# Query, key and value from two-part float32r operands, the patch bias as three bf16 rows, attention and experts in one block

**Profile.** One profiled execution on the slowest core, in us unless ns is written; L12 is line 12 of the kernel. 1 busy time (PEld: TensorE's weight loads), 2 busy tenths in 40 slices (PEclk: granted clock), 3 DMA queues, 4 the chain that ended last, 5 costly groups with the idle time before them and its releaser, 6 DMA issues. The chain is left out here.

```text
span 1293.5 us, 22968 instructions
## 1 busy us (share of the span) xinstructions
PE 1194.3 (92%) x7336; PEld 1075.4 (83%) x7336; DVE 921.2 (71%) x1346; ACT 529.3 (41%) x1614; POOL 872.8 (67%) x849
## 2 busy tenths in 40 slices
PE   5879999999999999999999987159999999999996
PEld 4668888888888888888888876159999999999995
DVE  2699999999999999999999995134444444444441
ACT  0434445444544454444544442123433343334331
POOL 1166789889898998988889898524444445444542
PEclk9989999999999999999999998669999999999998
DMA  9584020220211202112020000448777777777770
GB/s 293 213 142 165 1 96 24 92 99 14 99 47 68 99 13 99 59 56 99 14 101 14 13 16 14 159 160 264 228 258 250 262 241 256 251 256 245 253 255 11
DMA packets 71998, 171.36 MB, mean 132 GB/s; under 512 B 23727, under 2 KB 45468, under 8 KB 67314
## 3 DMA queue, kind: packets, MB, share of 16 engines
q1 hardware_dynamic: 62034, 150.85, 35.9%
q0 software_dynamic: 9888, 19.54, 4.4%
HBM read 142.42 MB, written 31.68 MB: 135 GB/s over the span
## 5 line engine op out<-in xcount | busy, mean ns | idle before, releaser
L739 POOL TENSOR_TENSOR at_av_prod<-at_weight,at_qv 128x1536 f32<-128x1536 f32 x196 | 438.8, 2259 | 64.2 <-PE at_p_yT L481 63.0
L568 DVE TENSOR_TENSOR at_qk_prod<-at_qv,at_p_k 128x2304 f32<-128x2304 f32 x98 | 250.0, 2551 | 25.6 <-ACT at_qv L540 20.1
L604 DVE TENSOR_REDUCE at_score<-at_qk_prod 128x288 f32<-128x2304 f32 x98 | 249.3, 2544 | 0.1
L926 POOL DMA_INDIRECT out<-experts_y_out,experts_token x108 | 109.6, 1015 | 182.4 <-DVE experts_y_out L973 180.3
L992 ACT ACTIVATE experts_hT<-experts_p_he,w 128x384 f32<-128x384 f32 x216 | 125.7, 582 | 230.8 <-PE experts_p_he L1018 225.0
L426 PE MATMUL at_p_h<-WT,x_sb 128*128 128x196 f32 x1176 | 217.1, 335 | 2.9 <-ACT at_unread L521 2.2
L1031 PE MATMUL experts_p_oe<-w,experts_hT 128*128 128x192 f32 x1296 | 216.6, 326 | 0.0
L481 PE MATMUL at_p_yT<-ident,at_av_prod 128*128 128x128 f32 x1764 | 212.1, 275 | 3.4 <-POOL at_av_prod L739 3.4
L1031 PEld LDWEIGHTS experts_p_oe<-w,experts_hT 128*128 128x128 f32 x1296 | 209.8, 190 | 0.0
L481 PEld LDWEIGHTS at_p_yT<-ident,at_av_prod 128*128 128x128 f32 x1764 | 201.7, 142 | 6.0 <-POOL at_av_prod L739 3.8
L1018 PE MATMUL experts_p_he<-experts_xn_part,w_part 128*128 128x384 f32 x1080 | 200.3, 343 | 1.8 <-DVE experts_xn_part L961 1.8
(11 more groups left out here) (126 smaller groups left out, 1428.5 us busy)
## 6 DMA issues: line engine op xcount, KB each, us to landing
w_part<-w_part SPq DMA_DIRECT2D x36, 1536.0 KB, 6.6
x_sb<-xT SPq DMA_DIRECT2D x84, 448.0 KB, 6.2
w<-w_rows SPq DMA_DIRECT2D x36, 675.0 KB, 3.9
experts_x_in<-rows SPq DMA_DIRECT2D x36, 288.0 KB, 3.3
experts_x_in<-rows SPq DMA_DIRECT2D x36, 103.5 KB, 3.0
w_part<-at_w_high SPq DMA_DIRECT2D x4, 768.0 KB, 4.9
w_part<-w SPq DMA_DIRECT2D x4, 768.0 KB, 6.8
w_rows<-w SPq DMA_DIRECT2D x4, 576.0 KB, 13.8
```

The costliest lines, as they stand in the source:

```text
L568: nc.vector.tensor_tensor(qk_prod[:].rearrange("p (h k f) -> p h k f", h=HEADS, k=HEADS), q.broadcast_to([128, HEADS, HEADS, DV]), k.broad ...
L604: nc.vector.reduce_sum(score[t.parity][:, t.two * HEADS:(t.two + 1) * HEADS] .rearrange("p h k s -> p (h k s)"), qk_prod[:].rearrange("p ( ...
L739: last = nc.gpsimd.tensor_tensor(piece.rearrange("p (k h d) -> p k h d", k=HEADS, h=h1 - h0), w[:, :, h0:h1].broadcast_to(shape), v.unsque ...
L926: nc.gpsimd.indirect_dma_start(out, bass.IndirectOffsetOnAxis(ap=token[u][:, i:i + 1], axis=0), y_out[u][:, i, :], None, bounds_check=N - ...
```

**Old kernel.**

| what | value |
|---|---|
| time, median of 3 runs | 1294.1 us (1293.87 to 1294.1) |
| the profiled execution's own time | 1295.7 us |
| its span | 1293.5 us |
| TensorE (PE) busy | 1194.3 us, 92% |
| its weight loads (PEld) busy | 1075.4 us, 83% |
| VectorE (DVE) busy | 921.2 us, 71% |
| ScalarE (ACT) busy | 529.3 us, 41% |
| GpSimd (POOL) busy | 872.8 us, 67% |

**Reference program.**

```python
tokens = jnp.einsum('npd,hd->nph', patches, W) + b           # 768 -> 192
...
qkv = x @ W_attn.T                                           # x: layer norm of tokens; 192 -> 576
q, k, v = jnp.split(qkv, 3, axis=-1)
q = q.reshape(B, N, H, 2, hd)
k = k.reshape(B, N, H, 2, hd)
v = v.reshape(B, N, H, 2 * hd)
...
y = (o1 - lam_full * o2) * (1.0 - LAMBDA_INIT)
return y.reshape(B, N, H * 2 * hd) @ W_out.T
...
expert = jnp.argmax(p_experts, axis=-1).reshape(-1)
h = jax.nn.gelu(jnp.einsum('tc,ech->eth', xt, w1) + b1[:, None, :], approximate=False)
out_all = jnp.einsum('eth,ehc->etc', h, w2) + b2[:, None, :]
out = jnp.take_along_axis(out_all, expert[None, :, None], axis=0)[0]
```

**Modification.** Query, key and value are made as the experts' first product already is: rows and weights are split into an upper part (the low 12 bits masked or rounded off) and the remainder, both float32r, and five products of parts are summed. The weights are split once, on VectorE and ScalarE ahead of the attention loop. The rows are split on the way: the transposed row goes to PSUM, ScalarE copies it out as float32r (the upper part), TensorE subtracts that copy from the PSUM by a product with the negated identity, and ScalarE copies the remainder. The 64 rows above 128 are laid out twice, so that upper and lower part fill one operand. The columns of the weights are reordered to query, half of key, value, half of key, in two halves of 288 columns, one PSUM bank each, where before query and value had one and key another. The bias is split into three bf16 rows and added by one bf16 product. On TensorE the sum of pieces and the rank product move ahead of query, key and value; on ScalarE the normed rows move to the step before (XN_AT). Two splits of expert weights move from steps 6 and 7 to 10 and 11. `attend` and `experts` share one block without a barrier between them; SyncE waits for the scatters, loads the first two tiles of rows, and only then the second tile's weights.

The diff, cut to its core, with the indentation of before; blocks that are only moved are left out:

```diff
+QKV_PIECES = ((0, 0, QKV_HALF), (QKV_HALF, QKV_HALF + KD, D), (QKV_HALF + D, QKV_HALF, KD))
+QKV_JOBS = ((0, 0, 0), (1, 0, 0), (0, 0, 1), (0, 1, 2), (1, 1, 2))
...
-        LOADS = 16 * 17
+        LOADS = 16 * 16
...
-        nc.vector.tensor_copy(c["bias"][:, D:DG], p_fold[0:1, at:at + E]).then_inc(made, 1)
+        nc.vector.tensor_copy(bias[:, D:DG], p_fold[0:KD, at:at + E]).then_inc(bias_step, 1)
+        dve.wait_ge(bias_zero, 1)
+        dve.wait_ge(bias_step, 1)
+        nc.vector.tensor_copy(c["bias"][0:1, :], bias[0:1, :]).then_inc(made, 1)
+        nc.vector.tensor_copy(piece[0][:], bias[:]).then_inc(bias_step, 1)
+        dve.wait_ge(bias_step, 2)
+        nc.vector.tensor_tensor(less[0][:], bias[:], piece[0][:], ALU.subtract).then_inc(bias_step, 1)
+        dve.wait_ge(bias_step, 3)
+        nc.vector.tensor_copy(c["bias"][32:33, :], less[0][32:33, :]).then_inc(made, 1)
...
-    SPLIT_IN = {4: (0, 1), 6: (2,), 7: (3,)}
+    SPLIT_IN = {4: (0, 1), 10: (2,), 11: (3,)}
+    XN_AT = 2
...
-        p_xT = ps("p_xT", [KD, ND, 256])
-        p_qv = ps("p_qv", [128, 512])
-        p_k = ps("p_k", [128, 512])
+        p_xT = ps("p_xT", [128, 2, 256])
+        p_qkv = ps("p_qkv", [128, 2, 512])
...
             def _(sp):
-                for j in range(2):
-                    expert = expert_of(sp, c, j)
-                    load_part(sp, c, dram, j, expert)
-                    load_w2(sp, c, dram, j, expert)
+                expert = expert_of(sp, c, 0)
+                load_part(sp, c, dram, 0, expert)
+                load_w2(sp, c, dram, 0, expert)
...
             def _(pe):
+                    t = At(i, u, NORM_AT)
+                    if t.there:
+                        pe.wait_ge(xn_done, t.tile + 1)
+                        wait(pe, low_copied, 2 * t.tile)
+                        for k in range(2):
+                            mm = nc.tensor.matmul(p_xT[:, 0, k * 128:(k + 1) * 128], xn[t.two][:, k * 128:(k + 1) * 128],
+                                                  c["ident"][:], is_transpose=True, start=k == 0, stop=False,
+                                                  skip_group_check=True)
+                        mm.then_inc(xt_done, 1)
                     t = At(i, u, PATCH_AT)
...
                     t = At(i, u, NORM_AT)
                     if t.there:
-                        pe.wait_ge(xn_done, t.tile + 1)
-                        wait(pe, xt_copied, t.tile)
-                        for k in range(ND):
-                            mm = nc.tensor.transpose(p_xT[:, k, 0:128], xn[t.two][:, k * KD:(k + 1) * KD], c["ident"][:])
-                        mm.then_inc(xt_done, 1)
+                        pe.wait_ge(xt_copied, t.tile + 1)
+                        nc.tensor.matmul(p_xT[:, 0, :].rearrange("p (x n) -> p x n", x=2), c["neg_ident"][:], xT[:, 0:3:2, :],
+                                         start=False, stop=True, skip_group_check=True).then_inc(less_xt_done, 1)
...
                     t = At(i, u, QKV_AT)
                     if t.there:
-                        pe.wait_ge(xt_copied, t.tile + 1)
+                        pe.wait_ge(low_copied, 2 * (t.tile + 1))
                         wait(pe, qkv_copied, t.tile)
-                        for k in range(ND):
-                            nc.tensor.matmul(p_qv[:, 0:2 * D].rearrange("p (x f) -> p x f", x=2), xT[:, k, :],
-                                             c["WqkvT"][:, k, :].rearrange("p (x f) -> p x f", x=3)[:, 0:3:2, :],
-                                             start=k == 0, stop=k == ND - 1)
                         wait(pe, qk_done, t.tile)
-                        for k in range(ND):
-                            mm = nc.tensor.matmul(p_k[:, 0:D], xT[:, k, :], c["WqkvT"][:, k, D:2 * D],
-                                                  start=k == 0, stop=k == ND - 1)
+                        for n, (wp, k, xp) in enumerate(QKV_JOBS):
+                            for half in range(2):
+                                mm = nc.tensor.matmul(p_qkv[:, half, 0:QKV_HALF], xT[:, xp, :],
+                                                      w_qkv[wp][:, k, half * QKV_HALF:(half + 1) * QKV_HALF],
+                                                      start=n == 0, stop=n == len(QKV_JOBS) - 1)
                         mm.then_inc(qkv_done, 1)
...
             def _(act):
-                        nc.scalar.copy(xT[:], p_xT[:, :, 0:128]).then_inc(xt_copied, 1)
+                        nc.scalar.copy(xT[:, 0:3:2, :], p_xT[:, 0, :].rearrange("p (x n) -> p x n", x=2)).then_inc(xt_copied, 1)
...
+                        act.wait_ge(less_xt_done, t.tile + 1)
+                        nc.scalar.copy(xT[:, 1, :], p_xT[:, 0, 0:128]).then_inc(low_copied, 1)
+                        nc.scalar.copy(xT[KB:128, 2, :], p_xT[KB:128, 0, 128:256]).then_inc(low_copied, 1)
...
-                        nc.scalar.activation(xn[t.two][:], h0_sb[t.u][:, 0:D], ACT.Identity, bias=shift[:, t.one],
-                                             scale=rstd[:, t.one]).then_inc(xn_done, 1)
+                        nc.scalar.activation(xn[t.two][:, 0:128], h0_sb[t.u][:, 0:128], ACT.Identity, bias=shift[:, t.one],
+                                             scale=rstd[:, t.one])
+                        nc.scalar.activation(xn[t.two][:, 128:D + KB].rearrange("p (x f) -> p x f", x=2),
+                                             h0_sb[t.u][:, 128:D].unsqueeze(1).broadcast_to([128, 2, KB]), ACT.Identity,
+                                             bias=shift[:, t.one], scale=rstd[:, t.one]).then_inc(xn_done, 1)
...
             def _(dve):
-                        k = p_k[:, 0:D].rearrange("p (h f) -> p h f", h=HEADS).unsqueeze(1)
+                        k = p_qkv[:, :, D:QKV_HALF].unsqueeze(1).broadcast_to([128, HEADS, 2, KD])
...
+                dve.wait_ge(c["qkv_loaded"], 48)
+                for at, was, n in QKV_PIECES:
+                    nc.vector.tensor_scalar(w_qkv_upper[:, :, at:at + n].bitcast(I32),
+                                            c["Wqkv"][:, :, was:was + n].bitcast(I32), UPPER, None,
+                                            ALU.bitwise_and).then_inc(qkv_masked, 1)
+                dve.wait_ge(qkv_masked, len(QKV_PIECES))
+                for at, was, n in QKV_PIECES:
+                    nc.vector.tensor_tensor(w_qkv[1][:, :, at:at + n], c["Wqkv"][:, :, was:was + n],
+                                            w_qkv_upper[:, :, at:at + n], ALU.subtract).then_inc(qkv_low, 1)
...
             def _(pool):
-                for u in range(STEPS):
-                    pool.wait_ge(scattered[u], 16 * (GROUPS // 2))
...
 def experts(nc, block, sem, c, a, dram, out, passed, scattered):
-        with nc.Block() as block:
...
+                for done in scattered:
+                    sp.wait_ge(done, 16 * (GROUPS // 2))
                 for j in range(2):
                     load_rows(j, first_row_of(sp, c, j))
+                expert = expert_of(sp, c, 1)
+                load_part(sp, c, dram, 1, expert)
+                load_w2(sp, c, dram, 1, expert)
...
-            "bias": sb("bias", [1, DG]),
-            "one_row": sb("one_row", [1, 128]),
-            "WqkvT": sb("WqkvT", [KD, ND, 3 * D]),
+            "bias": sb("bias", [KD, DG], BF16),
+            "one_row": sb("one_row", [KD, 128], BF16),
+            "neg_ident": sb("neg_ident", [128, 128], F32R),
+            "Wqkv": sb("Wqkv", [128, 2, 3 * D]),
```

More of the change, by code:

```diff
@@ L114, in prepare @@
         ones = sb("ones", [128, 128])
+        bias = sb("bias_f", [KD, DG])
+        less = [sb(f"bias_less{i}", [KD, DG]) for i in range(2)]
+        piece = [sb(f"bias_piece{i}", [KD, DG], BF16) for i in range(2)]
+        bias_step, bias_zero = sem("p_bias_step"), sem("p_bias_zero")
         p_mean = ctx.enter_context(nc.psum_tensor("p_mean", [KD, 512], F32))
@@ L268, in attend @@
         neg_half = sb("neg_half", [128, 1])
-        xn = [sb(f"xn{i}", [128, D]) for i in range(2)]
+        xn = [sb(f"xn{i}", [128, D + KB]) for i in range(2)]
         qv = [sb(f"qv{i}", [128, 2, D]) for i in range(GT)]
         qk_prod = sb("qk_prod", [128, HEADS * HEADS * DV])
+        w_qkv_upper = qk_prod[:, 0:2 * 3 * D].rearrange("p (k f) -> p k f", k=2)
         score = [sb(f"score{i}", [128, 2 * HEADS, HEADS, SUBS]) for i in range(2)]
@@ L275, in attend @@
         av_prod = [sb(f"av_prod{i}", [128, HEADS * D]) for i in range(2)]
-        xT = sb("xT", [KD, ND, 128])
+        xT = sb("xT", [128, 3, 128], F32R)
+        w_qkv = [sb(f"w_qkv{part}", [128, 2, 3 * D], F32R) for part in range(2)]
         yT = sb("yT", [128, 2, 128])
@@ new lines, in _, with step @@
+        @block.scalar
+        def _(act):
+            act.wait_ge(qkv_masked, len(QKV_PIECES))
+            nc.scalar.copy(w_qkv[0][:], w_qkv_upper).then_inc(qkv_high, 1)
+            def step(i, u):
+                t = At(i, u, NORM_AT)
+                if t.there:
+                    act.wait_ge(xt_done, t.tile + 1)
```

(217 more changed lines are left out.)

813 lines of the change are left out of this document (315 added, 498 removed).

**Outcome.** The kernel now needs 5.7% more time.

The changed kernel takes 1368.7 us (median of 4, 1367.48 to 1370.03) against 1294.1 us; the ratio is 1.0569, 95% interval 1.0549 to 1.059. It is 75 us slower.

The account below looks back on a forecast made before the run. TensorE sets the pace before, at 7.5 us per tile; VectorE takes over at 7.2. Gains of 27 us in attention and 6 between stages, less 2 for the bias chain, make 31 us: 1263, rounded to 1264 us, range 1243 to 1283.

Parts of the forecast that it names:

- the reading of the order: TensorE in attention: the rank product now stands ahead of query-key-value, so VectorE's 10.0 us wait for it should go.
- VectorE's 10.0 us of waiting for that product: VectorE in 300 us of attention: its wait for the rank product, 10.0 us, was expected to go.
- The rival named: Attention: shared banks and longer ScalarE copies make a 7.8 us loop, adding 29 us, about 1319 us; slower had chance 0.08.
- query, key and value at 1.6 us per tile: TensorE: ten two-part products of 288 columns, about 1.4 us by the expert stage's rate, against 2.3 us per tile before.
- the bias at 0.25: TensorE: one bf16 pass, estimated at 0.2 us, replaces the fp32 bias product of 0.6 us per tile.
- the product with the negated identity: TensorE: one such product comes back per tile, some 0.2 us.
- TensorE is busy for 6.7 us per tile: TensorE in attention: would fall from 7.5 to about 6.5 us per tile.
- VectorE is the limit as forecast: Attention: VectorE takes over from TensorE as the limit, at 7.2 us per tile.
- 6.0 us fewer between the stages: Between last scatter's issue and first expert instruction: 6 us of 13.65 us saved; scatters and padding must still land.
- the bias chain on VectorE: VectorE ahead of the first product: the bias chain adds about 2 us.
- 16.9 us instead of 27: Attention: 0.28 us saved per tile x 98 tiles is 27 us.
- the forecast left about 5: VectorE in 300 us of attention: 283.23 us busy and about 5 us of small gaps remain.

**Why the prediction was wrong.**

The forecast was 1264 us, 30 us faster; measured were 1368.7 us, 75 us slower.

- **Main cause, missed.** TensorE's sum of 18 pieces (1.88 us) was moved ahead of query, key and value. The projection before it must wait until VectorE has read the projection of the tile before, because both use one PSUM bank, and VectorE reads it only after the query-key multiply. So the sum came to stand inside a closed round. From start to start, signals included: multiply 2.47 us, residual add 0.50, projection 0.74, sum 1.88, query-key-value 1.60, copy 0.51, then the next multiply, 7.70 us in all. With this order undone (the sum behind query, key and value again, its copy too) the kernel took 1290.8 us, 78 us less; the order alone put into the kernel before cost 116 us (1410.9, a single run, beside 1295.0); and with the order kept but a second bank for the projection the kernel took 1303.6 us.
- **Where the round costs most.** An ordinary tile grew from 7.40 to 7.73 us in the mean, 18.1 us over the 77 steps in the middle of attention. The two steps of every seven in which experts are chosen cost 38.5 us there: the rank product, from which VectorE makes the rows, comes later, VectorE waits longer for it, and TensorE then stands before its projection (2.89 us in one such step) and goes on at a granted clock of 0.60.
- **The step that failed** is the reading of the order. The prediction took TensorE's new order as moving the rank product ahead of query, key and value, and so let VectorE's 10.0 us of waiting for that product (in 300 us) go. The description of the change says the same, and it is wrong: in the kernel before the rank product stands right behind the projection, ahead of query, key and value already. The change puts the sum between the two, so the rank product comes later, and the wait grew from 22.0 to 37.6 us over the whole attention; with the order undone it is 12.0 us, not zero. What the new order does to the chain of waits was put at nothing. The forecast added up busy time per engine, nearly right, but such a sum says nothing of a round through several engines. Before, query, key and value followed the projection directly; by the durations of the records that round was about 6.1 us, an estimate (2.55 + 0.35 + 0.7 + 2.0 + 0.5), and hidden under the 7.65 us of a tile.
- **The rival named** was a round of other members: query, key and value share a pair of banks, so that each product waits for the multiply, and ScalarE's row of copies is longer; at 7.8 us per tile it gave 1319 us. Both are still there with the order undone (1290.8 us), so neither makes the slowdown by itself. Ordinary tiles did come out near its 7.8 us, by another way and so by luck, and the mean over all tiles was 8.44.
- **A second cost, missed.** Two splits of expert weights were moved four steps later, which held back the stores of the split weights, and SyncE issues the next patches behind these: the loads began at 116.6 instead of 87.9 us, and TensorE stood 11.43 us. With the order undone and the two splits back at their old steps the kernel took 1277.5 us, 13.3 us less than with the order alone undone.
- **Right in size:** query, key and value at 1.6 us per tile (forecast 1.4) and the bias at 0.25 (0.2); the product with the negated identity took 0.36 (0.2). With order and splits undone TensorE is busy for 6.7 us per tile (6.5) and VectorE for 7.2, and VectorE is the limit as forecast, at 289.71 us of 300.
- **Right by luck:** 6.0 us fewer between the stages (forecast 6, taken out of 13.65 with no row for the share). The first multiply came 1.9 us later (forecast 2, for the bias chain on VectorE), but a wait for a load in the preparation grew by 1.5 us (13.0 to 14.5), and in the traces of the other variants of the changed kernel, which prepare the same, the first multiply stands 1.2 to 5.5 us later. What the bias chain costs is not shown.
- **Too large:** even with order and splits undone the gain is 17.5 us beside 1295.0, not 31. First to last multiply takes 724.7 us there against 741.6 before: 16.9 us instead of 27. The forecast had 7.5 us per tile before, from 40 tiles in 300 us, and 7.2 after; that difference is 0.29 us by its own figures, where it wrote 0.28. Measured were 741.6/97 = 7.65 and 724.7/97 = 7.47. VectorE's busy time per tile was 7.2 before as well (283.23 x 7.65/300), not 7.08, and with order and splits undone it is idle for 10.3 us of the 300, where the forecast left about 5.

A gap that repeats on the engine that should be full can mean, says the Trainium skill (Perfetto Trace Analysis, Optimization Strategy), that there is too little SBUF or PSUM for the next tile. This trace agrees: VectorE waited 22.6 us in 300 us for the copy ahead of its multiply, and 0.7 us with a second PSUM bank for the projection.

**What to carry to other kernels.**

When work on an in-order engine is reordered, don't only add up busy times: start at each single buffer, go round from its reader to its next writer, and add up everything that stands between in each engine's order; that round bounds the period just as the fullest engine does. A piece that nobody needs soon belongs behind the one that closes the round. A gap is a sign only on the engine that should be full: TensorE waited 46.7 us in 300 us before its projection in the slow kernel, and still 31.3 us in the fastest variant, where it cost nothing. And a producer moved later in a pipeline delays every transfer that stands behind its store in the same queue.

**What the runs showed of the hardware that was not expected.**

VectorE's subtract of 128x576 with one operand in PSUM took 0.75 us each time (753 to 755 ns, 49 times). With both in SBUF it took 0.76 us in the 8 cases in which GpSimd was not multiplying weights by values at the time, and 1.47 to 3.37 us in the 41 in which it was; the mean is 2.25. In the same run a multiply of VectorE of the same size, also with both operands in SBUF, never met GpSimd's multiply and took 0.75 to 0.76 us all 49 times. The Trainium skill (SBUF — State Buffer, Who interferes with whom) has it that a two-input VectorE operation with both inputs in SBUF takes turns with GpSimd's reads, one of them blocked for the whole instruction. The numbers agree: the slowest subtract took 2.61 us more than an undisturbed one, and the median of GpSimd's multiplies in that run is 2.61 us. Keeping the small softmax tile, the subtract's second operand, in PSUM was worth about 80 us here: with a second bank for the projection in both, the kernel took 1303.6 us against 1383.5 (another bank is shared instead).

While TensorE waited 11.4 us for patches the granted clock fell, and the first twelve products after it ran at half (PEclk, third from the right):

```profile
core 0: us, PE busy (x) PEld busy (x) DVE busy (x) ACT busy (x) POOL busy (x), PEclk, DMA share, GB/s
...
134.20:138.30 4.10, 4.07 (x12) 3.91 (x13) 0.00 (x0) 0.00 (x0) 0.00 (x0) 0.50 1.00 392
```

That is 1.2 GHz: 4.29 us for what takes 2.15 us at 2.4 GHz. This wait thus cost some 2 us more than its length. The same shows in the steps in which experts are chosen: after a wait of 2.89 us the granted clock was 0.60 over 4.2 us, and projection and sum took 4.27 us instead of 2.62. There a wait that lies in the closed round lengthens it a second time, by slower products.
